# Interleaving the four windowed units of a batch among its twelve linear ones

## The chip, the cores and the metric

One core of one Trainium2 chip runs the whole program. The metric is device time in microseconds (us) of one execution; the kernel before took 899.86 us (median of 3 runs, 896.58 to 900.97).

## The reference, cut to what matters

The program is one attention block, a mixture-of-experts feed-forward, an RWKV block and the feed-forward again, over 8 batches of 512 tokens with 128 channels. The change touches the attention block alone. That block adds two kinds of attention over 16 heads of 8 channels:

```python
q_phi = taylor_feature_map(q @ Wqf)          # linear attention, causal
k_phi = taylor_feature_map(k @ Wkf)
lin = linear_attention_causal(q_phi, k_phi, v)
win = sliding_window_attention(q, k, v)      # softmax over the last 65 keys
out = jnp.concatenate([lin, win], axis=-1) @ Wout
return x + out
```

The feature map holds 1, x and the products of x, so a linear weight is a square of (1 + q.k), up to constants, under a causal mask. A windowed weight is an exponential of masked scores, from which the maximum over the window is subtracted.

## The kernel before, in words

**Tiling.** For each batch the kernel works through 16 units. Units 0 to 11 are linear (`NL` is 12; three units for each of four groups of heads, which differ in the blocks of keys: 512, 384, or 256 and 128 query columns), units 12 to 15 are windowed ("local"). A unit has two halves (a = 0, 1). For each half TensorE writes scores into two PSUM banks (`lin_scores`, L602; `win_scores`, L611 and L616), ScalarE turns them into weights in `prob` (Square at L469, Exp at L473), and GpSimd masks the diagonal blocks of the linear ones (L415). Three units later (`LAG` = 3) TensorE multiplies the weights with the padded values into an accumulator, `acc` (L650). The score banks of half 0 are 0 and 1, of half 1 are 2 and 3.

**Side jobs.** Everything else takes banks 4 and 5: `turn` (transposing the tokens of batch b+2), three `proj` (q, k and a second k of batch b+2, each read by ScalarE at L451 and then VectorE at L534), `v` (values of batch b+1, read by ScalarE at L458), `max` (eight window-score jobs for batch b+1, L624 and L631, each over both banks 4 and 5 and reduced by VectorE at L573), `negmax` (transposes the negated maxima, L743; VectorE splits them in three parts, L553 to L556), `norm` (four per batch; transposes sums of batch b-1, L751; VectorE normalises at L561, L562, L563), `back` (two; L758, read by ScalarE at L462) and `out` (L768, read by VectorE at L570).

**Order.** `plan()` writes one list of jobs, and every engine walks that list, in order, doing its part. A unit is followed by the side jobs placed behind it. Before TensorE writes to a bank, `take` waits for the last reader of each bank that the job needs:

```python
def take(bank, banks, reader, value):
    for used in {free[k] for k in range(bank, bank + banks)} - {None}:
        pe.wait_ge(*used)
        pe.sem_inc(pe_go, 1)
    free[bank:bank + banks] = [(reader, value)] * banks
```

In batches 1 to 7 the side jobs stand behind units 0 to 5 and 7, and the eight `max` jobs behind units 8 to 15, one each. In batch 0 the two meet: `max` jobs of batch 0 stand behind units 2 to 7, after the side jobs of the same unit, and behind unit 8 the `negmax` job stands ahead of the first `max` of batch 1. The last batch has no `max`, `turn`, `proj` or `v`; batch 6 has no `turn` and `proj`.

**Transfers.** All of them are on SyncE's queue. For each batch b it stores the split maxima, waits until they have landed, loads them into three extra rows of `qs` (`negmax`, four DMAs, L314); stores the parts of q, k and the second k of batch b+2 in 18 DMAs (L270); loads `k2s` of batch b+2 once unit 11 has been weighted, and `qs` and `ks` once unit 15 has (L289). The windowed units need the loaded maxima (`nm_loaded`), and `max` jobs need the loaded `qs` and `ks`.

**Accumulators.** `acc` has two banks. Each holds half of the heads' sums of one kind: linear units 0 to 5 in bank 0, 6 to 11 in bank 1, windowed 12 and 13 in bank 0, 14 and 15 in bank 1. VectorE copies a finished half to `sums_sb` (L504), and `norm` waits for both copies of its kind.

Of the kernel before, what the change touches and what calls it, by code (L numbers as in the profile page):

```python
# [13 lines left out]
B = 8  # L14
# [99 lines left out]

def plan():

    LIN_UNITS, UNITS = 12, 16
# [9 lines left out]

    for b in range(B):
        behind, after, ahead = b > 0, b + 1 < B, b + 2 < B
        for n in range(UNITS):  # L130
            jobs += [("unit", b, n, 0, 0), ("unit", b, n, 1, 2)]
            late = 0 if behind else 1
            if n == 0 and behind:
                extra("negmax", b, 0)
            if n == late and ahead:
                extra("turn", b + 2, 0)
            if n in (1, 3) and behind:
                for half in range(2):
                    extra("norm", b - 1, n - 1 + half)
            if n == 2 + late and ahead:  # L140
                extra("proj", b + 2, 0)
                extra("proj", b + 2, 1)
            if n == 4 + late:
                if ahead:
                    extra("proj", b + 2, 2)
                if after:
                    extra("v", b + 1, 0)
            if n == 5 and behind:
                extra("back", b - 1, 0)
                extra("back", b - 1, 1)  # L150
            if n == 7 and behind:
                extra("out", b - 1, 0)
            if b == 0 and 2 <= n < 8:
                jobs += [("max", 0, m, 0, 4) for m in ((n - 2,) if n < 6 else (2 * n - 8, 2 * n - 7))]
            if b == 0 and n == 8:
                extra("negmax", 0, 0)
            if n >= 8 and after:
                jobs.append(("max", b + 1, n - 8, 0, 4))
# [6 lines left out]
def build_attention(nc, x_tiles, norm_w, Wq, Wk, Wv, Wqf, Wkf, Wout, X, ident, identb, mv, rstd, stats, half):  # L165
# [15 lines left out]
    with ExitStack() as ctx:  # L181
# [64 lines left out]
        def unit_no(b, n):  # L246
            return b * NU + n
# [12 lines left out]
        def _(sp):  # L260
# [44 lines left out]
            def negmax(b):  # L305
                u = b % 2
                sp.wait_ge(split_s, b + 1)
                sp.dma_start(negmax_dram[b], nm[:, u].rearrange("k c q -> k (c q)")).then_inc(nm_stored[u], 16)
                sp.wait_ge(nm_stored[u], 16 * (b // 2 + 1))
                rows = negmax_dram[b].rearrange("(h k) (c f q) -> h f c k q", h=2, f=2, q=WIN)  # L310
                for hh in range(2):
                    lo = HALF * hh + ROWS
                    for f in range(2):
                        sp.dma_start(qs[u][lo:lo + PARTS, :, :].rearrange("c m (w f q) -> c f (m w) q", f=2, q=WIN)[:, f],  # L314
                                     rows[hh, f]).then_inc(nm_loaded[u], 16)

# [41 lines left out]
        def _(pool):  # L358
# [40 lines left out]
            for kind, b, n, a, slot in jobs:  # L399
# [11 lines left out]
                if kind == "unit" and n < NL:  # L411
                    pool.wait_ge(exped, scores_read(b, n, a))
                    for kc, col in LIN[n % len(LIN)]:
                        m = prob[:, n % RP, a, :].rearrange("p (h n) -> p h n", h=2)[:, :, col:col + P]
# [17 lines left out]
        def _(act):  # L432
            for kind, b, n, a, slot in jobs:
                u = b % 2
                ps = sc[:, slot, :]
                if kind == "kweight":
# [26 lines left out]
                if kind == "unit":  # L463
# [3 lines left out]
                    if n < NL:  # L467
                        w = max(col + (TPB - kc) * P for kc, col in LIN[n % len(LIN)])
                        nc.scalar.activation(prob[:, n % RP, a, :].rearrange("p (h n) -> p h n", h=2)[:, :, 0:w],  # L469
                                             sc[:, slot:slot + 2, 0:w],  # L470
                                             ACT.Square, bias=1.0).then_inc(exped, 1)
                    else:
                        nc.scalar.activation(prob[:, n % RP, a, :], wide(slot), ACT.Exp, scale=float(HD) ** -0.5)\  # L473
# [3 lines left out]
        def _(dve):  # L477
# [23 lines left out]
            def copy_sums(b, c):  # L501
                last = (NL // 2 - 1, NL - 1, NL + 1, NU - 1)[c]
                dve.wait_ge(pv_s, unit_no(b, last) + 1)
                V.tensor_copy(sums_sb[:, c // 2, c % 2, :], acc[:, c % 2, :]).then_inc(copied, 1)  # L504

            copy_at = {}
            for b in range(B):
                for c, last in enumerate((NL // 2 - 1, NL - 1, NL + 1, NU - 1)):
                    copy_at[unit_no(b, last) + LAG] = (b, c)
# [11 lines left out]
            for kind, b, n, a, slot in jobs:  # L521
# [53 lines left out]
                if kind == "unit" and a == 1:  # L575
# [4 lines left out]
                    if (b, n) == (B - 1, NU - 1):  # L580
                        copy_sums(B - 1, 2)
                        copy_sums(B - 1, 3)

        @block.tensor
        def _(pe):
# [51 lines left out]
            def sums(u, n):  # L637
# [8 lines left out]
                for x, (w, col, width, at) in enumerate(todo):  # L646
                    for a in range(2):
                        for hh in range(2):
                            g = a + 2 * hh
                            mm = nc.tensor.matmul(acc[32 * g:32 * g + 32, j // 2, col:col + width],  # L650
                                                  vpad[u][:, w, 4 * g + j, :], prob[:, n % RP, a, at[hh]:at[hh] + width],
# [3 lines left out]
            def unit_sums(b, n):  # L655
                if n == 0:
                    pe.wait_ge(vready, 2 * b + 2)
                opens = (0, NL // 2, NL, NL + 2)
                if n in opens and 4 * b + opens.index(n) >= 2:
                    pe.wait_ge(copied, 4 * b + opens.index(n) - 1)  # L660
# [6 lines left out]
                sums(b % 2, n).then_inc(pv_s, 1)  # L667
# [796 lines left out]
```

## Time and profile before

| what | value |
|---|---|
| median of 3 runs | 899.86 us (896.58 to 900.97) |
| profiled execution, its own time | 896.83 us |
| its span, first to last instruction | 895.1 us |
| mean granted TensorE clock | 0.88 |
| TensorE busy over the span | 81% |
| attention, about | 0 to 420 us of the span |

The busy share is an average over all blocks of the program. The attention block is the stretch in which the change lies, so it is read by stretches of one batch, some 45 us each, and by what ended TensorE's idle time inside them. "Issue" as the end of a wait means that the engine waited for nothing that the profile shows. The granted clock is 1 at full speed (2.4 GHz) and 0.5 at half (1.2 GHz); a stretch that is partly at each shows a value between.

### The profile page before, as it was taken

What the parts mean: (1) busy time and instruction counts of PE and PEld (TensorE: products, weight loads), DVE (VectorE), ACT (ScalarE), POOL (GpSimd) and SP (SyncE); (2) the same over time, 40 slices, a digit from 0 to 9 for tenths busy, and PEclk for the clock granted to TensorE, in tenths of its full rate; (3) what the DMA queues carried; (4) which work ended last, traced back from release to release, by engine and by line L of the source; (5) the groups of instructions that cost most, each with busy time, mean ns of one, the idle gap of its engine ahead of it and who ended that gap; (6) DMA issues with size and microseconds to landing.
All of it is one profiled execution on the core that took longest, in us unless ns stands there. A gap on an engine that the chain in (4) does not pass through costs nothing. (4 is left out here: it accounts for less than half of the span.)

```text
span 895.1 us, 23618 instructions
## 1 busy us (share of the span) xinstructions
PE 726.1 (81%) x9107; PEld 506.4 (57%) x9107; DVE 489.7 (55%) x1110; ACT 410.6 (46%) x593; POOL 401.3 (45%) x646
## 2 busy tenths in 40 slices
PE   5777898989898999995918999960899482999994
PEld 2333545454545455544817999950444381999994
DVE  6855455555554553504584555533499657455552
ACT  2244576767676777780203333311665121333331
POOL 4845142424242425241215666621596413566662
PEclk9876899999999999997558999985799655899997
DMA  5783444534344442001982222204000225222220
GB/s 167 154 196 98 103 125 96 147 73 129 82 107 109 107 122 48 7 4 28 242 202 63 66 67 66 65 27 106 1 0 1 56 40 105 63 63 67 65 62 2
DMA packets 67500, 74.51 MB, mean 83 GB/s; under 512 B 11643, under 2 KB 60413, under 8 KB 65088
## 3 DMA queue, kind: packets, MB, share of 16 engines
q1 hardware_dynamic: 59856, 57.81, 27.4%
q0 software_dynamic: 6240, 14.93, 6.1%
q8 instruction: 76, 1.25, 0.7%
q10 hardware_dynamic: 1296, 0.27, 0.2%
q14 instruction: 32, 0.26, 0.1%
HBM read 40.63 MB, written 32.80 MB: 82 GB/s over the span
## 5 line engine op out<-in xcount | busy, mean ns | idle before, releaser
L469 ACT ACTIVATE prob<-scores 128x768 f32<-128x768 f32 (+1 forms) x192 | 165.1, 882 | 81.6 <-PE scores L602 80.4
L415 POOL TENSOR_SCALAR_AFFINE_SELECT prob<-prob 128x256 f32<-128x256 f32 x256 | 100.6, 408 | 206.6 <-ACT prob L469 204.8
L1131 PE MATMUL ffn_up<-ffn_xTs,ffn_w1c 128*128 128x128 f32 x1248 | 156.8, 280 | 1.0 <-DVE ffn_xTs L1102 1.0
L1131 PEld LDWEIGHTS ffn_up<-ffn_xTs,ffn_w1c 128*128 128x128 f32 x1248 | 150.0, 197 | 1.5 <-issue 1.5
L650 PE MATMUL acc<-prob,vpad 128*32 128x64 f32 (+4 forms) x3072 | 132.8, 303 | 13.1 <-issue 12.3
L1077 ACT ACTIVATE ffn_sa<-ffn_up 128x512 f32<-128x512 f32 x78 | 46.6, 597 | 156.9 <-PE ffn_up L1131 156.9
L573 DVE TENSOR_REDUCE mx<-scores 128x8 f32<-128x1024 f32 x64 | 78.3, 1224 | 71.5 <-PE scores L631 71.4
L1142 PE MATMUL ffn_y_ps<-w2s,ffn_hgT 128*128 x624 | 89.9, 287 | 4.1 <-DVE ffn_hgT L1113 2.0
L1042 POOL DMA_INDIRECT ffn_xt<-ffn_xn_dram,tokens x78 | 76.3, 978 | 35.5 <-issue 23.2
L1142 PEld LDWEIGHTS ffn_y_ps<-w2s,ffn_hgT 128*128 128x128 f32 x624 | 75.5, 191 | 21.7 <-issue 21.6
L650 PEld LDWEIGHTS acc<-prob,vpad 128*32 128x32 f32 x3072 | 56.7, 112 | 41.6 <-issue 31.0
L473 ACT ACTIVATE prob<-scores 128x1024 f32<-128x1024 f32 x64 | 65.1, 1023 | 30.8 <-PE scores L616 29.1
L1113 DVE TENSOR_TENSOR ffn_hgT<-ffn_up,ffn_sa 128x512 f32<-128x512 f32 x78 | 53.9, 691 | 44.0 <-PE ffn_up L1131 44.0
L602 PE MATMUL scores<-qs,k2s 48*128 48x256 bf16 (+3 forms) x512 | 71.3, 319 | 7.3 <-ACT prob L469 3.4
L1087 DVE SCALAR_TENSOR_TENSOR ffn_yo<-ffn_y_ps,ffn_xt 128x128 f32<-128x128 f32 x78 | 27.4, 351 | 70.0 <-PE ffn_y_ps L1142 70.0
L602 PEld LDWEIGHTS scores<-qs,k2s 48*128 48x128 bf16 x512 | 20.4, 94 | 70.8 <-issue 64.4
L1053 POOL DMA_INDIRECT x_dram<-ffn_yo,tokens x39 | 39.5, 1013 | 40.3 <-issue 23.1
L1053 POOL DMA_INDIRECT out_dram<-ffn_yo,tokens x39 | 39.7, 1017 | 39.8 <-issue 24.5
L1068 ACT ACTIVATE ffn_w1c<-w1s 128x512 f32 x78 | 48.3, 622 | 18.1 <-PEq L801 17.8
L504 DVE COPY sums_sb<-acc 128x512 f32<-128x512 f32 x32 | 22.1, 690 | 31.3 <-PE acc L650 30.3
L624 PE MATMUL scores<-maskq,identb 64*64 64x512 bf16 x256 | 27.7, 419 | 11.9 <-DVE mx L573 2.8
L1097 DVE COPY ffn_w1c<-w1s 128x512 f32 x78 | 33.2, 426 | 2.8 <-PEq L801 2.1
(216 smaller groups left out, 1119.8 us busy)
## 6 DMA issues: line engine op xcount, KB each, us to landing
parts_dram<-parts SPq DMA_DIRECT2D x144, 128.0 KB, 1.9
k2s<-parts_dram SPq DMA_DIRECT2D x16, 384.0 KB, 4.6
qs<-parts_dram SPq DMA_DIRECT2D x16, 384.0 KB, 4.7
ks<-parts_dram SPq DMA_DIRECT2D x16, 384.0 KB, 4.6
ffn_xn_dram<-xn SPq DMA_DIRECT2D x8, 516.0 KB, 9.7
ffn_xn_dram<-X SPq DMA_DIRECT2D x8, 512.0 KB, 9.7
w1s<-in_L_ffn_w_dram SPq DMA_DIRECT2D x8, 512.0 KB, 9.0
w2s<-in_L_ffn_w_dram SPq DMA_DIRECT2D x8, 256.0 KB, 8.4
```

Source lines behind the costliest of these rows:

```text
L415: sel = nc.gpsimd.affine_select(out=m, in_=m, compare_op=ALU.is_ge, fill=0.0, base=0, pattern=[[0, 2], [1, P]], channel_multiplier=-1)
L469: nc.scalar.activation(prob[:, n % RP, a, :].rearrange("p (h n) -> p h n", h=2)[:, :, 0:w], sc[:, slot:slot + 2, 0:w], ACT.Square, bias=1. ...
L473: nc.scalar.activation(prob[:, n % RP, a, :], wide(slot), ACT.Exp, scale=float(HD) ** -0.5)\
L573: V.tensor_reduce(mx[:, u, :, n, :], sc[:, slot:slot + 2, :].rearrange("p h (w k) -> p h w k", k=P), AX.X, ALU.max, negate=True).then_inc( ...
L602: mm = nc.tensor.matmul(sc[:, slot + hh, col:col + T - P * kc], k2s[u][rows, p, P * kc:P * kc + P], qs[u][rows, p, P * kc:], start=True, s ...
L650: mm = nc.tensor.matmul(acc[32 * g:32 * g + 32, j // 2, col:col + width], vpad[u][:, w, 4 * g + j, :], prob[:, n % RP, a, at[hh]:at[hh] + ...
L1042: nc.gpsimd.indirect_dma_start(out=xt[:, s % R, :], out_offset=None, in_=xn_dram, in_offset=bass.IndirectOffsetOnAxis(ap=tokens[:, s, 0:1] ...
L1053: nc.gpsimd.indirect_dma_start(out=rows_out, out_offset=bass.IndirectOffsetOnAxis(ap=tokens[:, s, 1:2], axis=0), in_=yo[:, s % R, :], in_o ...
L1068: nc.scalar.activation(w1c[:, s % 2, 0, :], w1s[:, bass.ds(e, 1)].rearrange("p e a n -> p (e a) n")[:, 0, :], ACT.Copy).then_inc(wa_s, 1)
L1113: nc.vector.tensor_tensor(hgT[:, s % Q].rearrange("p k n -> p (k n)"), up[:, s % 2, 1, :], sa[:, s % Q, :], ALU.mult).then_inc(hg_s, 1)
L1131: mm = nc.tensor.matmul(up[:, s % 2, a, P * k:P * k + P], w1c[:, s % 2, a, P * k:P * k + P], xT[:, s % R, :], start=True, stop=True)
L1142: mm = nc.tensor.matmul(y_ps[:, s % 2, 0:P], hgT[:, s % Q, k, :], w[:, k, :], start=k == 0, stop=k == KF - 1)
```

## The change

Batch 0 keeps its order of units. In batches 1 to 7 the windowed units stand at places 5, 7, 11 and 15 of the sixteen, the linear ones fill the others in order. The side jobs get new places: `proj` behind places 1, 2 and 6; `norm` behind 3 (two), 6 and 8; `v` behind 4; `back` behind 9 and 10; `out` behind 13. The `max` jobs stay behind places 8 to 15, after the side job of the same place. The store and the loads of the negated maxima go from SyncE's queue to ScalarE's: the store ahead of place 2's weights, the loads ahead of place 3's (10 and 11 in batch 0). SyncE loads `qs`, `ks` and `k2s` of batch b+2, in this order, after the last unit of batch b. Linear sums use accumulator bank 0, windowed sums bank 1. `prob` is indexed by the place.

```diff
+def unit_order(b):
+    if b == 0:
+        return list(range(UNITS))
+    local = {5: 0, 7: 1, 11: 2, 15: 3}
+    linear = iter(range(LIN_UNITS))
+    return [LIN_UNITS + local[pos] if pos in local else next(linear) for pos in range(UNITS)]
...
+    first = {1: [("turn", 2, 0)], 3: [("proj", 2, 0), ("proj", 2, 1)], 5: [("proj", 2, 2), ("v", 1, 0)], 8: [("negmax", 0, 0)]}
     for b in range(B):
...
+        later = {0: [("negmax", b, 0), ("turn", b + 2, 0)], 1: [("proj", b + 2, 0)], 2: [("proj", b + 2, 1)],
+                 3: [("norm", b - 1, 0), ("norm", b - 1, 1)], 4: [("v", b + 1, 0)],
+                 6: [("proj", b + 2, 2), ("norm", b - 1, 2)], 8: [("norm", b - 1, 3)], 9: [("back", b - 1, 0)],
+                 10: [("back", b - 1, 1)], 13: [("out", b - 1, 0)]}
+        for pos, n in enumerate(ORDER[b]):
             jobs += [("unit", b, n, 0, 0), ("unit", b, n, 1, 2)]
...
+            for kind, c, m in (later if b else first).get(pos, []):
+                if c < B:
+                    extra(kind, c, m)
...
+            if pos >= 8 and b + 1 < B:
+                jobs.append(("max", b + 1, pos - 8, 0, 4))
...
         def unit_no(b, n):
-            return b * NU + n
+            return b * NU + PLACE[b][n]
...
             for b in range(B):
-                negmax(b)
                 if b + 2 < B:
                     store_all(b + 2)
                     sp.wait_ge(stored[b % 2], SPLIT * (b // 2 + 2))
-                    sp.wait_ge(exped, scores_read(b, NL - 1, 1))
-                    load_k2(b + 2)
                     sp.wait_ge(exped, scores_read(b, NU - 1, 1))
                     load_q(b + 2)
                     load_k(b + 2)
+                    load_k2(b + 2)
...
         def _(act):
+            def store_negmax(b):
+                act.wait_ge(split_s, b + 1)
+                act.dma_start(negmax_dram[b], nm[:, b % 2].rearrange("k c q -> k (c q)")).then_inc(nm_stored[b % 2], 16)
+            def load_negmax(b):
+                u = b % 2
+                act.wait_ge(nm_stored[u], 16 * (b // 2 + 1))
...
+                if kind == "unit" and a == 0 and PLACE[b][n] == (2 if b else 10):
+                    store_negmax(b)
+                if kind == "unit" and a == 0 and PLACE[b][n] == (3 if b else 11):
+                    load_negmax(b)
...
-                V.tensor_copy(sums_sb[:, c // 2, c % 2, :], acc[:, c % 2, :]).then_inc(copied, 1)
+                V.tensor_copy(sums_sb[:, kind, half_no, :], acc[:, kind, :]).then_inc(copied, 1)
...
-                opens = (0, NL // 2, NL, NL + 2)
-                if n in opens and 4 * b + opens.index(n) >= 2:
-                    pe.wait_ge(copied, 4 * b + opens.index(n) - 1)
+                opens = {0: (b - 1, 0, 1), NL // 2: (b, 0, 0), NL: (b - 1, 1, 1), NL + 2: (b, 1, 0)}
+                if n in opens and opens[n][0] >= 0:
+                    pe.wait_ge(copied, copies(*opens[n])[0])
```

## Rows read from the trace of the kernel before

**Rows 1.** Page: busy time, share and instructions of each engine; the queue of instruction fetches.
```profile
PE 726.1 (81%) x9107; PEld 506.4 (57%) x9107; DVE 489.7 (55%) x1110; ACT 410.6 (46%) x593; POOL 401.3 (45%) x646
...
q8 instruction: 76, 1.25, 0.7%
```

**Rows 2.** Stretches: from:to, us, busy PE, PEld, DVE, ACT, POOL, clock, DMA share, GB/s.
```profile
195.00:240.00 45.00, 41.15 (x829) 22.59 (x821) 24.16 (x42) 31.93 (x40) 15.82 (x39) 1.00 0.44 108
...
409.00:420.00 11.00, 9.22 (x64) 7.41 (x55) 4.28 (x13) 1.19 (x2) 0.00 (x0) 0.57 0.01 1
```

**Rows 3.** Waits of TensorE from 105 to 411 us: in total, times, longest.
```profile
PE acc L650 <- issue: 12.3, 14, 2.2
PE scores L602 <- ACT prob L469: 2.2, 9, 0.3
PE scores L631 <- issue: 2.1, 2, 1.8
PE scores L751 <- DVEq L535: 1.9, 5, 0.4
PE scores L696 <- DVE ytok L563: 1.6, 5, 0.3
```

**Rows 4.** Timeline of TensorE at the end of attention: start, us, instruction, idle before.
```profile
405.00 1.99 PE L650 MATMUL acc<-prob,vpad 128*32 128x64 f32 x127 [1.23 <-issue]
408.83 0.54 PE L650 MATMUL acc<-prob,vpad 128*32 128x64 f32 x24 [1.84 <-issue]
409.30 1.09 PE L751 MATMUL scores<-ident,sums_sb 128*128 128x128 f32 x8
411.21 2.02 PE L751 MATMUL scores<-ident,sums_sb 128*128 128x128 f32 x8 [0.81 <-DVE ytok L563]
```

**Rows 5.** Stretches around one wait of batch 4, columns as in rows 2.
```profile
280.00:284.00 4.00, 2.19 (x108) 1.65 (x99) 1.11 (x1) 2.05 (x2) 0.00 (x0) 1.00 0.48 102
284.00:287.40 3.40, 3.31 (x80) 2.13 (x80) 1.64 (x2) 1.02 (x1) 0.41 (x1) 0.53 0.51 111
```

**Rows 6.** Waits of TensorE in batch 0, where side jobs stand ahead of maxima.
```profile
PE scores L624 <- DVEq L535: 2.5, 1, 2.5
PE scores L624 <- DVE nm L556: 2.0, 1, 2.0
...
PE scores L624 <- ACT vpad L458: 1.0, 1, 1.0
```

**Rows 7.** Timeline of batch 0, all engines: the copy of the values, then the next maxima.
```profile
62.94 0.66 ACT L458 ACTIVATE vpad<-scores 128x256 f32<-128x256 f32 x2 [0.29 <-PE scores L701]
...
63.89 0.41 PE L624 MATMUL scores<-maskq,identb 64*64 64x512 bf16 x4 [0.99 <-ACT vpad L458]
```

**Rows 8.** Timeline of VectorE: one normalisation, three steps.
```profile
243.52 0.19 DVE L561 TENSOR_SCALAR den<-scores 128x32 f32<-128x32 f32 x1 [1.19 <-PE scores L751]
243.75 0.35 DVE L562 RECIPROCAL rden<-den 128x32 f32<-128x32 f32 x1
244.14 0.42 DVE L563 TENSOR_TENSOR ytok<-scores,rden 128x256 f32<-128x256 f32 x1
```

**Rows 9.** Groups by line, ScalarE: busy us, mean ns, idle before; yT's copy, table load.
```profile
L462 ACT ACTIVATE yT<-scores 128x512 f32<-128x512 f32 x16 | 8.8, 601 | 10.9 <-PE scores L758 10.9
...
L438 ACT ACT_TABLE_LOAD x1 | 1.3, 1283 | 0.8 <-PEq L1454 0.8
```

**Rows 10.** Groups by line on VectorE: the addition of the output.
```profile
L570 DVE TENSOR_TENSOR X<-scores,X 128x512 f32<-128x512 f32 x7 | 4.8, 692 | 45.3 <-PE scores L768 45.3
```

**Rows 11.** Timeline of SyncE's queue in batch 2: loads of qs and ks, negated maxima.
```profile
146.68 5.09 SPq L289 DMA_DIRECT2D qs<-parts_dram  x2
155.94 5.04 SPq L289 DMA_DIRECT2D ks<-parts_dram  x2
165.55 0.45 SPq L308 DMA_DIRECT2D negmax_dram<-nm  x1
167.41 1.47 SPq L314 DMA_DIRECT2D qs<-negmax_dram  x4
```

More of the change, by code:

```diff
@@ L126, in extra @@
         side[0] = 9 - side[0]
+    first = {1: [("turn", 2, 0)], 3: [("proj", 2, 0), ("proj", 2, 1)], 5: [("proj", 2, 2), ("v", 1, 0)], 8: [("negmax", 0, 0)]}
     for b in range(B):
-        behind, after, ahead = b > 0, b + 1 < B, b + 2 < B
-        for n in range(UNITS):
-            jobs += [("unit", b, n, 0, 0), ("unit", b, n, 1, 2)]
[L132 to L158, printed above, removed]
@@ new lines, in plan @@
+        later = {0: [("negmax", b, 0), ("turn", b + 2, 0)], 1: [("proj", b + 2, 0)], 2: [("proj", b + 2, 1)],
[3 more added lines that the diff above has]
+        for pos, n in enumerate(ORDER[b]):
+            jobs += [("unit", b, n, 0, 0), ("unit", b, n, 1, 2)]
+            for kind, c, m in (later if b else first).get(pos, []):
+                if c < B:
+                    extra(kind, c, m)
+            if b == 0 and 2 <= pos < 8:
+                jobs += [("max", 0, m, 0, 4) for m in ((pos - 2,) if pos < 6 else (2 * pos - 8, 2 * pos - 7))]
+            if pos >= 8 and b + 1 < B:
+                jobs.append(("max", b + 1, pos - 8, 0, 4))
@@ L432, in _ @@
         def _(act):
+            def store_negmax(b):
[4 more added lines that the diff above has]
+                act.wait_ge(nm_stored[u], 16 * (b // 2 + 1))
+                rows = negmax_dram[b].rearrange("(h k) (c f q) -> h f c k q", h=2, f=2, q=WIN)
+                for hh in range(2):
+                    lo = HALF * hh + ROWS
+                    for f in range(2):
+                        act.dma_start(qs[u][lo:lo + PARTS, :, :].rearrange("c m (w f q) -> c f (m w) q", f=2, q=WIN)[:, f],
+                                      rows[hh, f]).then_inc(nm_loaded[u], 16)
             for kind, b, n, a, slot in jobs:
@@ L499, in tokens_in, with copy_sums @@
                 h.then_inc(hn_s, 1)
[L501 to L504 removed]
+            def copy_sums(b, kind, half_no):
+                dve.wait_ge(pv_s, unit_no(b, copies(b, kind, half_no)[1]) + 1)
+                V.tensor_copy(sums_sb[:, kind, half_no, :], acc[:, kind, :]).then_inc(copied, 1)
             copy_at = {}
             for b in range(B):
[L508 to L509 removed]
+                for kind in range(2):
+                    for half_no in range(2):
+                        copy_at[unit_no(b, copies(b, kind, half_no)[1]) + LAG] = (b, kind, half_no)
             V.memset(ks[0][:], 1.0).then_inc(pads_s, 1)
@@ L580, in _ @@
                     if (b, n) == (B - 1, NU - 1):
-                        copy_sums(B - 1, 2)
-                        copy_sums(B - 1, 3)
+                        for k in range(B * NU, B * NU + LAG):
+                            if k in copy_at:
+                                copy_sums(*copy_at[k])
         @block.tensor
@@ L635, in max_scores, with sums @@
                 return mm
-            def sums(u, n):
+            def sums(u, n, slot):
                 if n < NL:
@@ L746, in _ @@
                     take(slot, 1, normed, 4 * b + n + 1)
-                    pe.wait_ge(copied, 4 * b + 2 * (n // 2) + 2)
+                    pe.wait_ge(copied, max(copies(b, n // 2, half_no)[0] for half_no in range(2)))
                     for k in range(TPB // 2):
```

39 lines of the change are left out of this document (18 added, 21 removed).

## Prediction, made before the changed kernel was run

> **What bounds the kernel now.** I read the attention stage, the only one that changes, by stretches of one batch, then what TensorE waited for inside them, then the timeline around the longest waits. In batch 3 TensorE is busy for 41.15 of 45.00 us at full clock, VectorE for 24.16, ScalarE for 31.93 [rows 2]. So TensorE's own instructions set the pace, the change removes none of them, and all that it can win or lose is the time in which TensorE stands still: some 4 us a batch.
>
> The first row of its waits says where that time is: 12.3 us in 14 waits ahead of the sums, ended by "issue", and 2.1 us more ahead of the maxima [rows 3]. These waits fall in the middle of a run of like matmuls, whose operands were ready. Between the two at the end of attention lie 127 matmuls, with as many weight loads 254 instructions, and those took 1.99 us to run and 3.83 us from the end of one wait to the end of the next (405.00 to 408.83) [rows 4]. The page counts 76 instruction fetches of 1.25 MB in all, about 16 KB each, and TensorE has 2 x 9107 matmuls and weight loads, 240 to a fetch, which with its semaphore instructions comes to the 254 [rows 1]. So I read them as waits for TensorE's own instruction stream: where small matmuls stand close together, one block of instructions is used up before the next has come. The windowed units are that place: 64 recorded matmuls of sums and 40 of scores each, four units in a row, with 20 for a maximum beside each.
>
> Such a wait can cost twice. After 280 to 284 us, in which TensorE was busy for 2.19 us of 4.00, the granted clock of the next 3.40 us was 0.53, that is mostly the lower level of 1.2 GHz [rows 5]. At the end of attention the same: eight transposes took 1.09 us before the clock fell and 2.02 after [rows 4], and 409 to 420 shows 0.57 [rows 2].
>
> **What the change takes away.** The list below is against the profiled execution's own 896.83 us (span 895.1). Its time lies at the lower end of the three runs shown, whose median is 899.86; I keep its scale, and the range's upper end covers the 3 us between.
>
> Fetch waits: 12.3 + 2.1 = 14.4 us [rows 3]. With the windowed units apart, a wait should remain only where the sums of one (place 14) meet the scores of the next (place 15), beside two maxima. I keep one wait of the mean size, 12.3 / 14 = 0.88 us, in each of the six batches with maxima, 5.3 us, so 9.1 go. Bounds: none and all 14.4.
>
> The Trainium skill, page "Runtime: NRT & Kernel Launch", section "Instruction fetch mechanics", holds that instructions come in blocks of 16 KiB, fetched ahead, and that crossing a block's end is mostly hidden. The block's size agrees with the 16 KB above; that it is hidden the trace does not bear out here, with 1.84 us at one crossing. By that rule nothing of the 9.1 would go, and the sum would stand 9.1 higher.
>
> Crowded side jobs: `norm` waits 1.9 us for VectorE's work on the projections and the third projection 1.6 us for the normalisation [rows 3]. With one such job at most places both go: 3.5 us. The 2.2 us behind ScalarE's weights [rows 3] I leave, since ScalarE gets more to do.
>
> Clock: without the wait of batch 4 its half-speed stretch goes; 3.31 us of work would take half, so 1.6 us. Of the end (1.09 against 2.02, and as much for the two jobs after it) I count 1.9 us, about half of what the lower clock adds over 8 us of work [rows 2, 4]. Bounds 0 and 3.8.
>
> Together 9.1 + 3.5 + 1.6 + 1.9 = 16.1 us.
>
> **What it adds.** The new places of the side jobs put four of them directly ahead of a `max` job: the last `norm` at place 8, `back` at 9 and at 10, `out` at 13. A `max` job writes banks 4 and 5, so `take` makes TensorE wait for the engine that reads the job just written, and all units behind it in TensorE's queue wait too, which hold the scores that ScalarE and GpSimd need next. Before, batches 1 to 7 never had such a pair. Batch 0 has it, and shows the price: 1.0 us behind the values, 2.0 behind the split maxima, 2.5 in all behind projections, some of it at the lower clock [rows 6]. The nearest is the values: ScalarE's copies end at 62.94 + 0.66 = 63.60, the next maxima start at 63.89, so 0.29 us lie between the reader's end and TensorE's first matmul [rows 7]. With that:
> `norm`: from 243.52 to 244.14 + 0.42 is 1.04 us of VectorE [rows 8], with 0.29 some 1.35. `back`: ScalarE copies for 0.60 [rows 9], with 0.29 some 0.9, and 0.2 for the weights that it is still computing: 1.1, twice. `out`: 0.69 [rows 10] and 0.29, 1.0. That is 4.55 us a batch, in batches 1 to 6 (the last has no maxima): 27.3 us, over 24 pairs 1.14 each. Bounds for one pair: 0.4, what a `norm` waited for VectorE at most [rows 3], and 2.0 to 2.5 [rows 6]. I take 1.14, since the row of the values is the same kind of job ahead of the same kind of maxima.
>
> Negated maxima: the store takes 0.45 us and the four loads 1.47 us of an issuing queue [rows 11]. SyncE loses them at no gain that I count: it waited 1.86 us between the two [rows 11], and its loads of `qs`, `ks` and `k2s`, three pairs of about 9.3 us each (146.68 to 155.94) [rows 11], 28 us, leave 17 of a batch's 45 for the stores, and `k2s`, now last, is needed only a batch later. On ScalarE everything behind them waits: weights, the copies of `v` and `proj`, so TensorE's next scores. Its two added waits should be over when it comes to them: a place lasts 45 / 16 = 2.8 us, the split starts two places ahead of the store, and one place lies between the store and its landing after 1.86 us. The 0.45 lies beside the sums of place 2. Of the 1.47 at place 3 TensorE's own two `norm` jobs, 1.09 us [rows 4], cover most; 0.4 us stay, seven times: 2.8 us. Bounds 0 and 7 x 1.92 = 13.4. The Exp among Squares costs no table load, there is one in the whole stage [rows 9]. The accumulator by kind costs nothing: between the two halves of a kind always stands a unit of the other kind, whose sums cover VectorE's copy (0.69 us, as long as the addition [rows 10]); if that cover failed, the copy would be paid at most twice a batch. GpSimd's residual moves from place 12 to 5 and VectorE's normalised tokens from 14 to 11; the one is idle for 29, the other for 21 of 45 us [rows 2], and GpSimd's masks are needed three units later, so I cost them at nothing.
>
> **Sum.** 896.8 - 16.1 + 27.3 + 2.8 = 910.8, said as **911 us**.
>
> **Rivals.** *The pairs are cheap (slower turns into faster).* Place: the same four places. TensorE would have stood there anyway, for the next block of instructions, which comes in during the pair's wait. At the lower price, 0.4 us, the 24 pairs cost 9.6 us, and the sum is 893; with all fetch waits gone it is 888. It decides below (16.1 - 2.8) / 24 = 0.55 us a pair. For it: 127 of 254 instructions were used up in a fraction of a fetch's time [rows 4], so some waits coincide. Against it: batch 0 shows no pair under 0.99 us [rows 6, 7]. Chance 0.22, centre 890.
>
> *The clock falls with the pairs.* Three of them stand within three places. In batch 4 one stretch of 4.00 us with 1.81 idle was followed by the lower clock for some 3.4 us, at a cost of 1.6 [rows 5]. Once in each of six batches that is 10 us more: 921. For it: batch 0's pairs. Against it: each is shorter than that idle time. Chance 0.17.
>
> *The negated maxima come late.* They are needed at place 5 now, two places or some 5.6 us after their issue, and their transfers meet the loads of `qs`, of which one half takes about 4.6 us (half of 9.3) [rows 11]; 1.47 + 4.6 is 6.1, and the store can be late as well. A wait of 1 us in seven batches: 918. The Trainium skill, page "DMA: Bandwidth & Descriptors", section "Issuing engines are not separate DMA queues", says that transfers from several engines run interleaved on the same DMA engines, so ScalarE's queue would not spare them this. No run here shows it yet. Chance 0.07.
>
> *The gaps are not the fetch's*, and stay: 911 + 9.1 = 920. Against it: 254 instructions from wait to wait [rows 4]. Chance 0.04. The page's rule on crossing a block's end, above, leads to this case. *It does nothing that can be measured*: pairs near 0.55 us, gains and losses cancel, 897. Chance 0.10.
>
> **How the numbers follow.** The forecast gets 0.40. Half a per cent is about what a measurement of this kernel can tell from no change: 892.3 to 901.3. Faster: 0.15 of the cheap pairs' 0.22. Same: their other 0.07, the 0.10, and 0.03 of the forecast's low end, 0.20. Slower: 0.37 + 0.17 + 0.07 + 0.04 = 0.65. The range runs from the cheap pairs' lower part, 889, to the clock's case with 3 us for the scale and a little of ScalarE's upper bound, 927; some 0.1 is left out on each side. The forecast's own range is 903 to 917.
>
> **What would show it.** Among TensorE's waits "issue" ahead of the sums should fall from 12.3 to about 5 us and the waits of `norm` and `proj` should vanish. New: L624 waiting for VectorE (L563, L570) and ScalarE (L462), 24 times, about 27 us. A batch should last some 47 us instead of 45. If L624 waits under 13 us in all, the forecast is wrong by the first rival; if the clock row shows values under 0.9 in batches 1 to 6, by the second; if L611 waits for `qs<-negmax_dram`, by the third.

## The result, and the profile after

The changed kernel takes 929.35 us (median of 4 runs, 923.08 to 940.27), the kernel before on the same chip 900.41 us (896.58 to 902.84): ratio 1.034 (1.027 to 1.041). It is slower, as forecast, but by twice as much, and outside the range by 2 us. The first profiled execution of the changed kernel was a disturbed one, so the rows below are of a second, 921.08 us with a span of 919.4.

Lines of the code have moved: linear scores L602 are now L616, windowed scores L625 and L630, maxima L638 and L645, sums L664, `norm` L765. First, what TensorE waited for from the start of batch 1 to the end of attention (in total, times, longest):

```profile
PE scores L638 <- ACT yT L475: 10.9, 12, 1.0
PE scores L638 <- DVE ytok L576: 10.2, 6, 1.8
PE scores L616 <- ACT prob L482: 6.2, 10, 1.6
PE scores L638 <- DVE X L583: 5.9, 6, 1.0
PE acc L664 <- issue: 4.8, 4, 2.0
PE scores L625 <- DMA qs<-negmax_dram: 3.5, 2, 1.8
PE scores L616 <- issue: 2.2, 1, 2.2
```

The three rows with L638 are the pairs: 24 waits, 27.0 us, and by kind 1.70 for `norm`, 0.91 for `back` and 0.98 for `out`. None of them stood in the kernel before. "Issue" ahead of the sums fell from 12.3 [rows 3] to 4.8, and the rows of `norm` and of the third projection are gone. The linear scores' wait for ScalarE's weights grew from 2.2 [rows 3] to 6.2, and a wait for the negated maxima is new.

Then stretches, columns as in rows 2: batches 1 to 6 (the ones with maxima), batch 7, and the surroundings of one pair.

```profile
100.10:401.50 301.40, 255.62 (x5007) 140.64 (x5002) 140.14 (x235) 189.83 (x237) 97.19 (x240) 0.95 0.37 91
401.50:444.50 43.00, 38.25 (x770) 23.06 (x767) 13.52 (x36) 29.04 (x36) 14.29 (x36) 1.00 0.02 5
177.00:181.70 4.70, 3.02 (x99) 2.07 (x102) 2.31 (x8) 2.77 (x4) 0.81 (x2) 1.00 0.44 87
181.70:188.50 6.80, 5.87 (x114) 3.68 (x106) 2.89 (x4) 2.89 (x4) 1.58 (x4) 0.52 0.37 97
```

The same two stretches of the kernel before:

```profile
104.90:370.20 265.30, 245.91 (x4952) 136.73 (x4950) 138.95 (x235) 191.59 (x236) 96.46 (x239) 0.99 0.40 100
370.20:419.70 49.50, 42.27 (x828) 26.38 (x817) 13.36 (x36) 28.82 (x36) 14.30 (x36) 0.91 0.02 5
```

Batches 1 to 6 grew by 36.1 us, batch 7 shrank by 6.5: together 29.6 us, the size of the measured difference. What follows them is 475.4 us of span before and 474.9 now. (The part ahead of batch 1 ended 4.8 us earlier in this execution; two profiles of one and the same code, below, show it end 2.6 us apart.) In the six batches TensorE's idle time went from 265.30 - 245.91 = 19.4 to 301.40 - 255.62 = 45.8 us, and its busy time grew by 9.7 although its work is nearly the same (55 more of some 5000 recorded matmuls fall into it). That second part is in the main the clock, 0.99 before and 0.95 now. To give it a size I cut the stretches into slices of 2 us and add up busy time x (1 - granted clock), the time that the lower level added: 2.4 us before, 12.4 now. In batch 7 it went the other way, from 3.8 to 0.0.

The timeline around that pair, at place 8 of batch 2 (start, us, engine, instruction, idle before):

```profile
178.28 0.66 PE L765 MATMUL scores<-ident,sums_sb 128*128 128x128 f32 x4
...
178.97 0.19 DVE L574 TENSOR_SCALAR den<-scores 128x32 f32<-128x32 f32 x1 [0.97 <-PE scores L765]
179.20 0.35 DVE L575 RECIPROCAL rden<-den 128x32 f32<-128x32 f32 x1
179.59 0.42 DVE L576 TENSOR_TENSOR ytok<-scores,rden 128x256 f32<-128x256 f32 x1
...
180.61 0.41 PE L638 MATMUL scores<-maskq,identb 64*64 64x512 bf16 x4 [1.68 <-DVE ytok L576]
```

The transposes end at 178.94; VectorE takes 1.04 us, to 180.01, as in rows 8; TensorE's first matmul follows 0.60 us later. Linear scores and sums, which use neither bank 4 nor 5, stand behind L638 in TensorE's queue all that time. From 181.7 on the granted clock is 0.52 for 6.8 us, nearly all at 1.2 GHz.

### The profile page after: what moved, and what is told of

It reads as the page before. It is cut to its first block and busy times, and to the rows that moved or that the text cites. A ratio compares the mean times of both kernels' runs of the same rounds, so it can differ in the third digit from the quotient of the medians.

```text
span 938.6 us, 23631 instructions
## 1 busy us (share of the span) xinstructions
PE 735.3 (78%) x9107; PEld 509.8 (54%) x9107; DVE 491.1 (52%) x1110; ACT 409.4 (44%) x593; POOL 402.9 (43%) x646
## 3 DMA queue, kind: packets, MB, share of 16 engines
q1 hardware_dynamic: 56048, 57.02, 26.6%
## 5 line engine op out<-in xcount | busy, mean ns | idle before, releaser
L409 POOL TENSOR_SCALAR_AFFINE_SELECT prob<-prob 128x256 f32<-128x256 f32 x256 | 103.5, 419 | 264.1 <-ACT prob L482 263.4
L664 PE MATMUL acc<-prob,vpad 128*32 128x64 f32 (+4 forms) x3072 | 135.8, 313 | 6.0 <-issue 6.0
L1056 POOL DMA_INDIRECT ffn_xt<-ffn_xn_dram,tokens x78 | 76.4, 980 | 35.8 <-issue 23.1
L616 PE MATMUL scores<-qs,k2s 48*128 48x256 bf16 (+3 forms) x512 | 71.7, 321 | 17.4 <-ACT prob L482 12.4
L664 PEld LDWEIGHTS acc<-prob,vpad 128*32 128x32 f32 x3072 | 58.0, 115 | 34.6 <-issue 26.7
L616 PEld LDWEIGHTS scores<-qs,k2s 48*128 48x128 bf16 x512 | 21.1, 95 | 74.5 <-issue 68.1
L638 PE MATMUL scores<-maskq,identb 64*64 64x512 bf16 x256 | 28.8, 425 | 38.9 <-ACT yT L475 10.7
L1082 ACT ACTIVATE ffn_w1c<-w1s 128x512 f32 x78 | 48.3, 622 | 18.6 <-PEq L815 18.1
L547 DVE TENSOR_TENSOR rem<-scores,parts 128x512 f32<-128x512 f32 x24 | 16.4, 685 | 60.6 <-ACT parts L464 60.6
L638 PEld LDWEIGHTS scores<-maskq,identb 64*64 64x64 bf16 x256 | 8.8, 105 | 51.5 <-issue 50.7
```

The lines of the kernel that those rows point to most:

```text
L409: sel = nc.gpsimd.affine_select(out=m, in_=m, compare_op=ALU.is_ge, fill=0.0, base=0, pattern=[[0, 2], [1, P]], channel_multiplier=-1)
L616: mm = nc.tensor.matmul(sc[:, slot + hh, col:col + T - P * kc], k2s[u][rows, p, P * kc:P * kc + P], qs[u][rows, p, P * kc:], start=True, s ...
L664: mm = nc.tensor.matmul(acc[32 * g:32 * g + 32, int(n >= NL), col:col + width], vpad[u][:, w, 4 * g + j, :], prob[:, slot, a, at[hh]:at[hh ...
L1056: nc.gpsimd.indirect_dma_start(out=xt[:, s % R, :], out_offset=None, in_=xn_dram, in_offset=bass.IndirectOffsetOnAxis(ap=tokens[:, s, 0:1] ...
L1082: nc.scalar.activation(w1c[:, s % 2, 0, :], w1s[:, bass.ds(e, 1)].rearrange("p e a n -> p (e a) n")[:, 0, :], ACT.Copy).then_inc(wa_s, 1)
```

## The experiments

For one execution of each kernel (two of pairs alone) the table gives the stretch from batch 1 to the end of attention, TensorE's idle and busy time in it (us less busy in the view by stretches), the time that the lower clock added (as above, 2 us slices), and parts of the idle time from all rows of TensorE's waits: the pairs, instructions ("issue"), and weights and negated maxima together.

| kernel | stretch | idle | busy | lower clock | pairs | issue | weights + maxima |
|---|---|---|---|---|---|---|---|
| before | 314.8 | 26.6 | 288.2 | 6.3 | 0 | 16.2 | 3.2 |
| changed | 344.4 | 50.5 | 293.9 | 12.4 | 27.0 | 9.5 | 10.1 |
| pairs alone | 349.8 | 54.8 | 295.0 | 9.1 | 28.0 | 15.7 | 5.4 |
| pairs alone, again | 350.0 | 56.2 | 293.8 | 7.6 | 28.3 | 17.2 | 4.5 |
| pairs alone, filled | 352.5 | 32.6 | 319.9 | 10.4 | 2.2 | 19.3 | 5.1 |
| changed, filled | 351.4 | 35.2 | 316.2 | 11.5 | 0 | 18.0 | 12.9 |
| one pair | 323.4 | 35.8 | 287.6 | 4.7 | 5.9 | 18.4 | 4.0 |
| ScalarE's queue alone | 317.5 | 29.3 | 288.2 | 6.2 | 0 | 17.7 | 3.8 |
| accumulators alone | 315.8 | 26.9 | 288.9 | 6.4 | 0 | 15.6 | 2.3 |
| changed, pairs undone | 318.8 | 29.4 | 289.4 | 9.7 | 0 | 12.9 | 12.2 |
| that, every third place | 320.9 | 28.6 | 292.2 | 12.8 | 0 | 20.5 | 4.1 |
| changed, every third place | 367.8 | 65.5 | 302.3 | 17.4 | 29.6 | 19.8 | 10.8 |

Each line is one execution. How far it can be trusted the two profiles of pairs alone show, which are of the same code: 1.4 us in idle time, 1.5 in the lower clock. Most falls of the clock add 1.7 us, the longest here 4.8, so one fall more or less moves that column. In the two filled lines "issue" also holds what is left of the pairs' waits behind the added work, up to 5 us.

**Pairs alone.** The kernel before, with `norm`, `back` and `out` at their new places and nothing else. It was run twice.

```diff
-            if n in (1, 3) and behind:
-                for half in range(2):
-                    extra("norm", b - 1, n - 1 + half)
+            for half in {1: (0, 1), 3: (2,), 8: (3,)}.get(n, ()):
+                if behind:
+                    extra("norm", b - 1, half)
...
-            if n == 5 and behind:
-                extra("back", b - 1, 0)
-                extra("back", b - 1, 1)
-            if n == 7 and behind:
+            if n in (9, 10) and behind:
+                extra("back", b - 1, n - 9)
+            if n == 13 and behind:
                 extra("out", b - 1, 0)
```

> The kernel before, with only the last norm, the two back and the out moved behind units 8, 9, 10 and 13, ahead of the maxima. Theory A (three costs: the pairs, the negated maxima that come late on ScalarE's queue, and a clock that falls after both): L624 waits 24 times for the readers, 25 to 28 us in all, two to six half-speed stretches follow in batches 1 to 6, crowded waits go; 915 to 928 us, ratio 1.02 to 1.03. Theory B (the pairs' waits are taken up by instruction waits that were there before): under 905 us. Theory C (the order of the units and ScalarE's queue make the whole loss): within 0.5% of before.

> The kernel with the four pairs alone, once more, as the measure for the next one on the same chip. Theory A2: ratio 1.03 to 1.05, L623 waits 26 to 29 us.

Measured: 923.87 us, ratio 1.042 (1.026 to 1.058), more than the 1.02 to 1.03 expected; again: 923.63 us, 1.034 (1.024 to 1.043). TensorE's waits in the first of them, where the maxima are L623:

```profile
PE scores L623 <- ACT yT L461: 11.4, 12, 1.3
PE scores L623 <- DVE ytok L562: 10.7, 6, 2.0
PE acc L649 <- issue: 10.3, 10, 2.1
PE scores L623 <- DVE X L569: 5.9, 6, 1.0
```

The pairs by themselves bring as much as the whole change: 28.0 us of waits, and 28.2 us more idle time than before. The waits for instructions stay at 15.7 of 16.2, so the pairs' waits didn't absorb them, which the first rival needed.

**Pairs undone.** The changed kernel with the same side jobs at places 0 to 7, none ahead of a maximum.

```diff
-                 3: [("norm", b - 1, 0), ("norm", b - 1, 1)], 4: [("v", b + 1, 0)],
-                 6: [("proj", b + 2, 2), ("norm", b - 1, 2)], 8: [("norm", b - 1, 3)], 9: [("back", b - 1, 0)],
-                 10: [("back", b - 1, 1)], 13: [("out", b - 1, 0)]}
+                 3: [("norm", b - 1, 0), ("norm", b - 1, 1)], 4: [("v", b + 1, 0), ("norm", b - 1, 2)],
+                 5: [("norm", b - 1, 3), ("back", b - 1, 0)], 6: [("proj", b + 2, 2), ("back", b - 1, 1)],
+                 7: [("out", b - 1, 0)]}
```

> The changed kernel, with every side job behind places 0 to 7, so that none stands ahead of a maximum in batches 1 to 6. Theory A: the 26.7 us of L638's waits go and with them the half-speed stretches at places 8 to 13; the late maxima stay (11 us of L616 behind ScalarE, 4 to 6 us of L625 behind the DMA); 890 to 902 us. Theory C: still 918 us or more. If the clock is no cost of its own, 904 to 908 (931 less 26).

Measured: 893.0 us, ratio 1.003 (0.998 to 1.008). Its stretches of batches 1 to 6 and batch 7:

```profile
101.10:375.70 274.60, 250.85 (x5008) 139.24 (x5000) 140.23 (x236) 191.84 (x237) 97.56 (x240) 0.96 0.40 99
375.70:419.90 44.20, 38.50 (x771) 23.22 (x767) 13.62 (x36) 29.33 (x36) 14.37 (x36) 1.00 0.02 5
```

and its waits:

```profile
PE scores L616 <- ACT prob L482: 9.6, 12, 2.1
PE acc L664 <- issue: 8.7, 7, 2.7
PE scores L645 <- issue: 3.0, 2, 1.7
PE scores L625 <- DMA qs<-negmax_dram: 2.6, 3, 1.1
```

Without the pairs the loss is gone, but no gain is left either, where the sum had 13.3 us of it (16.1 less 2.8). Batch 7 does gain 5.3 us (49.5 to 44.2). Batches 1 to 6 lose 9.3 (265.3 to 274.6). Over the whole stretch waits for instructions fell by only 3.3 us, waits for ScalarE's weights and the negated maxima rose by 9.0 (table), and the clock in batches 1 to 6 is 0.96 against 0.99.

**ScalarE's queue alone.** The kernel before, with the negated maxima on ScalarE's queue.

```diff
-                negmax(b)
...
+                if kind == "unit" and a == 0 and n == (2 if b else 10):
+                    store_negmax(b)
+                if kind == "unit" and a == 0 and n == (3 if b else 11):
+                    load_negmax(b)
```

> The kernel before, with only the store and loads of the negated maxima on ScalarE's queue, ahead of units 2 and 3. Theory A: the store lands late, because it meets the loads of qs; ScalarE stands ahead of unit 3, TensorE waits 1 to 2.6 us for weights in each of seven batches, 8 to 12 us in all, and one to four half-speed stretches follow; windowed units at 12 never wait for the maxima; 906 to 918 us. Rival (the wait at ScalarE comes from the new order, not from the transfer): within 0.5% of before.

Measured: 890.21 us, ratio 1.002 (0.996 to 1.007): no cost that can be measured, and the first theory (906 to 918) was wrong. The waits for weights rose by 0.6 us. Here two projections stand behind unit 2 and give the store time to land, and the loaded rows are needed only at place 12. So the queue by itself is harmless; what the move costs in the changed kernel depends on the order around it, next.

The changed kernel's queues at places 2 and 3 of batch 2, in order of time (SPq and ACTq are the issues of SyncE's and ScalarE's DMAs):

```profile
156.94 5.08 SPq L297 DMA_DIRECT2D qs<-parts_dram  x2
...
161.00 0.46 ACTq L430 DMA_DIRECT2D negmax_dram<-nm  x1
...
163.62 0.60 ACT L464 ACTIVATE parts<-scores 128x512 bf16<-128x512 f32 x1 [0.24 <-PE scores L710]
163.63 2.51 ACTq L439 DMA_DIRECT2D qs<-negmax_dram  x4
...
164.83 0.39 PE L616 MATMUL scores<-qs,k2s 48*128 48x512 bf16 x2
...
166.24 3.41 ACT L482 ACTIVATE prob<-scores 128x1024 f32<-128x1024 f32 x4 [2.02 <-PE scores L616]
...
167.41 0.34 PE L616 MATMUL scores<-qs,k2s 48*128 48x384 bf16 x2 [1.16 <-ACT prob L482]
```

The store landed 2.3 us after its issue, at 163.3, while ScalarE was still on the work of place 2; its last copy (L464) starts at 163.62 and the loads follow at 163.63, so here the store held nothing up. The four loads take 2.51 us to issue, against 1.47 on SyncE's queue [rows 11]. The scores for ScalarE were there at 165.22; it starts on them at 166.24, when its queue is through with the DMAs, and TensorE waits 1.16 us for a free bank at 167.41. The row names the scores as what ended ScalarE's idle time, but they had been there for 1.0 us.

This is one batch of seven. In these batches, 1 to 7, the four loads took 1.41 to 2.51 us to issue, the store landed after 1.8 to 4.1 us, and TensorE waited 0.17 to 1.59 us for weights behind the loads, 5.0 us in all. The longest of these waits is in batch 1: there the store was issued 0.57 us behind half of the load of `qs` (103.99 and 104.56) and landed after 4.1 us, and ScalarE stood for it. In batch 7, with no load of SyncE's beside it, it landed after 1.8 us. The Trainium skill, page "DMA: Bandwidth & Descriptors", section "Issuing engines are not separate DMA queues", says that transfers run on the same DMA engines whichever engine started them; these two landings agree with that. What makes the issue of the loads longer is not shown: in batch 6 it took 1.41 us right behind half of a load of `qs` (360.61 and 360.98).

**Accumulators by kind alone.**

```diff
-acc[32 * g:32 * g + 32, j // 2, col:col + width]
+acc[32 * g:32 * g + 32, int(n >= NL), col:col + width]
...
-                opens = (0, NL // 2, NL, NL + 2)
-                if n in opens and 4 * b + opens.index(n) >= 2:
-                    pe.wait_ge(copied, 4 * b + opens.index(n) - 1)
+                opens = {0: 4 * b - 2, NL // 2: 4 * b + 1, NL: 4 * b, NL + 2: 4 * b + 3}
+                if opens.get(n, 0) > 0:
+                    pe.wait_ge(copied, opens[n])
```

> The kernel before with one accumulator bank for each kind, in the old order of the units, where the second half of a kind follows the first at once. Theory A2: the sums that open a half wait for VectorE's copy, behind unit 5 and behind unit 13, 0 to 1 us each; 0 to 10 us in all, so 894 to 904, ratio 1.00 to 1.01. If the new accumulators were a hidden cost of the change, over 1.015.

Measured: 892.6 us, ratio 1.006 (1.002 to 1.011). Its own new wait (the row below) is 1.0 us; what makes up the rest of the 0.6% stays open. In the changed kernel no such wait appears, since a unit of the other kind stands between the halves.

```profile
PE acc L650 <- DVE sums_sb L504: 1.0, 2, 0.8
```

**One pair.** The kernel before, with `out` alone moved, behind unit 13.

```diff
-            if n == 7 and behind:
+            if n == 13 and behind:
                 extra("out", b - 1, 0)
```

> The kernel before with the out job alone moved from behind unit 7 to behind unit 13, ahead of a maximum: one pair a batch instead of four. Theory A2: six waits of 0.9 to 1.0 us for VectorE (L570), 5.9 us in all, ratio 1.004 to 1.010, a dose of one in proportion to four. If it is the clock that costs, and it falls only where three pairs stand close together: the same 6 us or less.

Measured: 900.71 us, ratio 1.013 (1.008 to 1.018), 7 to 16 us, more than the 1.004 to 1.010 expected.

```profile
PE scores L624 <- DVE X L570: 5.9, 6, 1.0
```

Six waits, 0.98 us each, the same as in the changed kernel: the price goes with the number of pairs. Idle time rose by 9.2 us, so 3.3 us more than the pairs themselves; 2.2 of those are waits for instructions.

**Filled pairs.** To see whether the clock falls because TensorE stands still at the pairs, it gets added work there: matmuls of 512 columns into the other bank, six after a `norm` and four after the others. First in the changed kernel, then in pairs alone.

```diff
+                if pair:
+                    other = 9 - slot
+                    if free[other]:
+                        pe.wait_ge(*free[other])
+                        pe.sem_inc(pe_go, 1)
+                    for k in range(6 if kind == "norm" else 4):
+                        nc.tensor.matmul(sc[:, other, :], identb[:], identb[:].unsqueeze(1).broadcast_to([P, TPB, P]),
+                                         start=True, stop=True)
```

> The changed kernel, with TensorE running four (after norm six) 512-column multiplications into the free one of the two banks while it would wait for the reader of the side job. This adds work that leaves the output alone. Theory A: the waits themselves stay as time, 27 us, but the clock no longer falls behind them, only behind the late maxima: five or more of the ten half-speed stretches go; 912 to 922 us against 923 to 931. Rival (the lower clock there costs nothing, since TensorE waits anyway): 925 to 935.

> The kernel with the four pairs alone, in which TensorE runs four (after norm six) 512-column multiplications into the free bank while it would wait; added work that leaves the output alone. If falls of the clock behind the pairs cost time, 3 to 10 us less than the run beside it, and fewer half-speed stretches; if the waits are the whole cost, the same within 0.5%, or up to 5 us more where the added work outlasts a wait.

Measured: 929.28 us, ratio 1.046 (1.030 to 1.061), and 924.64 us, 1.036 (1.028 to 1.045). No time came back, but the falls of the clock behind the pairs went. In pairs alone, filled, the pairs' waits fell to 2.2 us. Three of its stretches: behind one filled `norm`, around a wait for instructions, and behind that wait:

```profile
176.40:183.20 6.80, 6.30 (x63) 2.65 (x60) 2.45 (x2) 4.62 (x6) 1.62 (x4) 1.00 0.60 196
202.50:206.20 3.70, 1.33 (x54) 0.90 (x52) 1.07 (x4) 1.75 (x3) 0.81 (x2) 1.00 0.16 22
206.20:213.00 6.80, 6.33 (x97) 4.54 (x98) 2.54 (x7) 2.20 (x3) 1.17 (x3) 0.50 0.50 107
```

The two executions of pairs alone have eight falls of the clock in batches 1 to 6, six of them right behind a wait of `norm` (1.7 to 2.0 us) and two behind a wait for instructions. With the added work three are left there, all behind waits for instructions of 2.2 to 2.8 us; the fourth, at the end of attention, adds 3.8 of the 10.4 us. In the changed kernel two of six falls are behind `norm` and one behind a `back` together with a wait for instructions. Filled, it has none behind a pair, but four behind waits for instructions and two behind waits for weights. So TensorE's standing still at `norm` does bring the clock down; once that is filled, other waits do, and the sum stays near what it was (10.4 against 9.1 and 7.6, 11.5 against 12.4).

**The changed kernel once more.**

> The changed kernel once more, on the same chip as the kernels sent with it, and with a profile of a second execution. Theory A2 (the pairs alone make the loss; the rest of the change sums to about nothing): ratio 1.03 to 1.04, L638 waits 25 to 28 us behind its three readers. For the part of the clock: if falls of the clock at the pairs cost time of their own, the kernel with filled pairs (before it, on another chip, 1.046 of the kernel before) should have come out lower than this one; if its ratio and this one's agree within their intervals, the clock is no large part.

Measured: 926.72 us (921.08 to 937.46), ratio 1.048 (1.041 to 1.055), above the 1.03 to 1.04 expected, beside a median of 888.66 us of the kernel before. Its first execution is the profile shown above.

**Later loads.** Pairs undone, with the windowed units at every third place and the loads one place later, so that the store has time to land; then the same two edits in the changed kernel, pairs kept.

```diff
-    local = {5: 0, 7: 1, 11: 2, 15: 3}
+    local = {6: 0, 9: 1, 12: 2, 15: 3}
...
-                if kind == "unit" and a == 0 and PLACE[b][n] == (3 if b else 11):
+                if kind == "unit" and a == 0 and PLACE[b][n] == (4 if b else 11):
```

> The changed kernel with every side job behind places 0 to 7 as in the run before, the windowed units at places 6, 9, 12 and 15, and the loads of the negated maxima one place later (4). Theory A2 with a late store as the second cost: ScalarE no longer stands ahead of place 3, the 9.6 us of L616 behind it fall to 2 to 4, L625 does not wait for the DMA; instruction waits 8 to 14 us; 880 to 890, ratio 0.985 to 0.995. Rival (the late store costs nothing that shows, ScalarE waits in the shadow of TensorE): ratio 0.998 to 1.008 as with the pairs undone alone.

> The changed kernel with its four pairs kept, the windowed units at places 6, 9, 12 and 15, and the loads of the negated maxima one place later. Theory A2: L616 no longer waits for ScalarE (6 to 11 us before), L625 less for the DMA, L638 still 25 to 28 us; if those waits count in full, ratio 1.020 to 1.030; if waits for instructions take their place, as they did with the pairs undone (8 + 4.4 + 3.9 us against 8.5 + 3.0), no better than the changed kernel, 1.033 to 1.048.

Measured: 893.48 us, ratio 1.005 (1.001 to 1.008), and 945.71 us, 1.062 (1.053 to 1.070). The first one's waits:

```profile
PE acc L664 <- issue: 8.7, 6, 2.6
PE scores L630 <- issue: 4.4, 3, 1.7
PE scores L645 <- issue: 3.9, 3, 2.4
PE scores L625 <- DMA qs<-negmax_dram: 2.8, 3, 1.5
PE scores L625 <- issue: 2.0, 1, 2.0
...
PE scores L616 <- ACT prob L482: 1.0, 3, 0.4
```

The waits for weights did go, from 9.6 us to 1.0, and the time stayed: waits for instructions rose from 12.9 to 20.5 us in all. But the edits do more than take a wait away. Sums follow their scores by three places (`LAG`), so with the windowed units three places apart the sums of one fall between the two halves of the scores of the next, with a maximum ahead and behind, three times a batch:

```profile
185.65 0.40 PE L630 MATMUL scores<-qs,ks 51*128 51x64 bf16 x16
185.98 0.86 PE L664 MATMUL acc<-prob,vpad 128*32 128x64 f32 x44
188.36 0.53 PE L664 MATMUL acc<-prob,vpad 128*32 128x64 f32 x20 [1.52 <-issue]
188.82 0.39 PE L625 MATMUL scores<-identb,maskq 64*128 64x64 bf16 x4
189.05 0.40 PE L630 MATMUL scores<-qs,ks 51*128 51x64 bf16 x16
```

Eleven of its eighteen waits for instructions, 16.7 of the 20.5 us, lie at these places. The order packs the small matmuls closer, so the run does not show that waits for instructions take the place of other waits.

With the pairs kept it became worse than the changed kernel, and than either expectation. The waits for weights and maxima did not fall there (10.8 against 10.1), waits for instructions rose by 10.3 us, the pairs by 2.6 and the lower clock by 5.0, together 18.6 of the 23.4 us by which the stretch grew. Why the waits for weights and maxima stay there and go without the pairs is open. No order that was tried is clearly faster than the kernel before.

## Why the prediction was wrong, step by step

Slower was right, and so was the main loss. Of the forecast's +14.0 us the pairs were +27.3 and everything else -13.3, and it is the second part that failed. Against the +29.6 us of the profile:

| step | forecast | measured |
|---|---|---|
| pairs | +27.3 | +27.0 |
| fetch waits | -9.1 | -6.7 |
| crowded side jobs | -3.5 | -2.7 |
| clock | -3.5 | +6.1 |
| negated maxima on ScalarE | +2.8 | +6.9 |
| left over | 0 | -1.0 |

(Fetch waits: issue 16.2 to 9.5. Negated maxima: 3.5 us of waits for the loads, and 3.4 more for weights, all put down to the move. Side jobs: the idle rows in no other column, 5.3 to 2.6.)

**Clock: wrong in sign, 9.6 us, the step that failed most.** "Without the wait of batch 4 its half-speed stretch goes" counted the falls that the kernel before had, and took the new order to have none. In batches 1 to 6 the lower clock added 10.0 us more instead of 1.6 less. What stands ahead of a fall the traces show: in the twelve executions of the table the clock fell 54 times between the start of batch 1 and the end of attention, and each time TensorE had just stood still for 1.4 to 2.5 us, in one wait or two, whatever it waited for. The six falls of the changed kernel stand behind two waits of `norm` (6.0 us of lower clock), a `back` together with a wait for instructions (1.7), two more waits for instructions (3.4) and one wait for the maxima (1.7). Waits of 1 us by themselves, as for `back` and `out`, brought none, and of the six waits of `norm` only two did.

So the second rival was right in kind, and near in size (10), but not in its place: it named three pairs close together, and the falls came behind `norm` alone and behind waits that have nothing to do with the pairs. Which waits a fall follows differs even between the two executions of pairs alone, so how many falls an execution gets is in part luck; kernels with the units in the old order and one pair or none lose 2.4 to 6.4 us in batches 1 to 6. The gain at the end of attention, 3.8 us against the 1.9 counted, is luck as well: pairs alone, twice, and accumulators alone keep the old order of the units and have no fall there either.

**Negated maxima: undersized, 4.1 us.** The bounds of 0 and 13.4 hold it. The sum took the store for covered, ScalarE's issue for 1.47 us and what TensorE would feel of it for 0.4 us, seven times, 2.8. TensorE waited 5.0 us behind the loads in the seven batches: the issue took up to 2.51 us, and in batch 1 the store landed after 4.1 us and not 1.86. The third rival, 1 us in each of seven batches, was of the right kind: L625 waits for `qs<-negmax_dram` 3.5 us, but twice and not seven times.

**Fetch waits: right in kind, 2.4 us short.** That these waits are the fetch's, and not as the fourth rival had it, the transfers on the queue of [rows 1] show: all 20 of the kernel before ended 1.3 to 1.6 us after such a transfer had ended, and all seven of the changed kernel 1.2 to 1.5 us after one. For the two of [rows 4] the transfers ran from 402.4 to 403.7 and from 406.2 to 407.4, the waits ended at 405.00 and 408.83. (The page has a second queue of instruction transfers, q14 with 32, which the prediction's count of 76 "in all" leaves out.)

The forecast left one wait a batch where the sums of a windowed unit (place 14) meet the scores of the next (place 15), 5.3 us. Four waits stand there in the six batches, longer than the mean size it took, 6.3 us in all. A fifth, 2.2 us, stands at place 10, where the sums of the unit at place 7 meet the scores at place 11; the forecast had not listed that meeting. With two short ones elsewhere that makes 9.5 us. Every third place is no test of units that stand apart, as the sums fall among the scores there.

Whether instructions also come in while TensorE waits for something else is not shown, and pairs alone speaks against counting on it: 28 us of other waits, and 15.7 and 17.2 us of waits for instructions as before. The Trainium skill, page "Runtime: NRT & Kernel Launch", section "Instruction fetch mechanics", calls the crossing of a block's end mostly hidden; the waits of 2.0 and 2.2 us in the changed kernel don't bear that out.

**Crowded side jobs** gained 2.7 of 3.5 us.

**Pairs: right in the sum, by two errors that cancel.** `norm` took 1.70 for 1.35, since 0.60 and not 0.29 us lie between VectorE's end and TensorE's first matmul; `back` took 0.91 for 1.1, which is the copy of 0.60 and 0.31 of hand-over and leaves nothing for weights; `out` 0.98 for 1.0. The first rival, pairs near 0.4, was wrong: no kind is below 0.9. What the pairs do beyond their waits was not in the sum: alone, they add 28 to 30 us of idle time but 35 us of the stretch. The lower clock is 1.3 to 2.8 of the rest; what else makes TensorE's busy time grow stays open.

**A batch** was to last 47 us; the six last 301.4 / 6 = 50.2, against 44.2 before.

## What to carry to other kernels

Where every engine walks one list in order, look first for a job that stands directly ahead of another that reuses its buffers: the wait is the reader's whole time plus the hand-over (here 0.9 to 1.7 us), everything behind it on the queue pays, and moving such a job behind an independent one removes it. Count a removed wait as gain only when you have named the next limit behind it: here the instruction waits that stayed, weights and the clock took back all 13 us that the rest of the change was to bring. When you spread dense jobs out, count also where the work that follows them lands: every third place, with sums three places behind, put them together again. Test a change of several parts by its parts; one of them alone gave the whole loss.

## What the runs showed of the hardware

TensorE's waits for instructions follow the transfers that bring them: all 20 in the kernel before ended 1.3 to 1.6 us after a transfer of about 16 KB on the instruction queue [rows 1], and in the twelve executions the starts of two such transfers never lay closer than 3.3 us between the start of batch 1 and the end of attention. Where 254 instructions were used up in 1.99 us [rows 4], TensorE stood still. The granted clock fell 54 times in these executions, each time just behind 1.4 to 2.5 us in which TensorE had stood still, for instructions, VectorE, weights or a DMA alike; not every such wait was followed by a fall (two of six waits of `norm` in the changed kernel). Four small DMA issues took 1.41 to 2.51 us on ScalarE's queue in the changed kernel and 1.38 to 1.47 on SyncE's in the kernel before, and the activations behind them stood. A store of 48 KB landed after 4.1 us when a load of 384 KB had been issued 0.57 us ahead of it on another queue, and after 1.8 us with no such load beside it.
